# Filler, value and denominator products in four column quarters of 32, with the denominators' queries split over the quarters, in a fused attention and feed-forward layer

**Trace summary.** The page is one execution under the profiler, slowest core; times in us unless marked ns, Lnnn a source line. Parts: engine busy times, 40 slices in busy tenths (PEclk is TensorE's granted clock), DMA queues, the critical chain, the costliest instruction groups (busy, mean ns, idle before and its releaser), DMA issues.

```text
span 615.7 us, 14727 instructions; the slowest of 8 cores (611.3 to 615.7 us)
## 1 busy us (share of the span) xinstructions
PE 555.7 (90%) x5152; PEld 262.8 (43%) x5152; DVE 338.6 (55%) x659; ACT 366.9 (60%) x460; POOL 69.0 (11%) x152
## 2 busy tenths in 40 slices
PE   0787899999999999999989999999999999998693
PEld 0443454544444444444434444444444444443241
DVE  5536878865765333333432246657574856564556
ACT  2212433346777768888868776656666766576450
POOL 1301111111112121010101010010101010101014
PEclk9988999999999999999999999999999999999998
DMA  7999722250110000025051012222222262110003
GB/s 183 164 217 183 154 70 53 52 121 2 35 20 18 18 2 2 2 35 104 2 104 39 1 37 68 76 72 72 72 71 72 72 212 100 40 37 4 2 3 137
DMA packets 27434, 42.01 MB, mean 68 GB/s; under 512 B 16722, under 2 KB 16850, under 8 KB 26852
## 3 DMA queue, kind: packets, MB, share of 16 engines
q1 hardware_dynamic: 24448, 28.84, 16.1%
q0 software_dynamic: 2016, 11.03, 10.6%
q10 hardware_dynamic: 900, 1.21, 0.7%
HBM read 40.03 MB, written 8.39 MB: 79 GB/s over the span
## 4 chain that ended last, share of the span: by engine, by line
PE 74%; DVE 10%; issue 8%; ACT 5%; DMA 2%; DVEq 1%; ACTq 0%; SPq 0%
PE psF L441 41%; PE psO L564 16%; PE psS L532 11%; ACT P L689 4%; PE psS L538 4%; PE psF L442 1%; DMA QO<-x 1%; DMA tgT<-tg 1%; DVE wv L813 1%; DVE oc L871 1%; DVE VA L763 1%; DVE stats L746 1%; DVE stats L747 1%; DVE rot L784 1%; DVE QO L913 1%
## 5 line engine op out<-in xcount | busy, mean ns | idle before, releaser
L689 ACT ACTIVATE P<-psS,biasc 128x1024 bf16<-128x1024 f32 (+1 forms) x320 | 298.7, 982 | 112.9 <-PE psS L538 57.1
L441 PE MATMUL psF<-xnT,wqk 128*64 128x512 bf16 x512 | 129.6, 395 | 3.2 <-ACT xnT L613 1.4
L442 PE MATMUL psF<-xnT,wqk 128*64 128x512 bf16 x512 | 129.9, 396 | 0.0
L532 PE MATMUL psS<-QO,KT 64*128 64x512 bf16 (+3 forms) x640 | 103.5, 350 | 17.8 <-ACT P L689 16.5
L564 PE MATMUL psO<-P,VA 128*64 128x512 bf16 (+3 forms) x636 | 111.1, 348 | 0.2
L1012 POOL TENSOR_SCALAR_AFFINE_SELECT P<-P 128x256 bf16<-128x256 bf16 x128 | 53.4, 427 | 508.1 <-ACT P L689 507.9
L564 PE MATMUL psO<-P,ones 128*64 128x512 bf16 (+3 forms) x636 | 109.1, 348 | 0.0
L441 PEld LDWEIGHTS psF<-xnT,wqk 128*64 128x64 bf16 x512 | 52.0, 113 | 64.7 <-issue 30.0
L441 PE MATMUL psF<-wqk,xnT 128*64 128x512 bf16 x256 | 65.2, 381 | 5.8 <-DVE wv L813 3.8
L532 PEld LDWEIGHTS psS<-QO,KT 64*128 64x128 bf16 x640 | 28.4, 93 | 88.7 <-issue 80.0
L442 PE MATMUL psF<-wqk,xnT 128*64 128x512 bf16 x256 | 65.5, 383 | 0.0
(11 more groups left out here) (109 smaller groups left out, 643.1 us busy)
## 6 DMA issues: line engine op xcount, KB each, us to landing
wv<-x SPq DMA_DIRECT2D x12, 512.0 KB, 3.7
y<-wv SPq DMA_DIRECT2D x24, 256.0 KB, 2.1
QO<-x SPq DMA_DIRECT2D x8, 512.0 KB, 7.5
KT<-x SPq DMA_DIRECT2D x8, 512.0 KB, 6.9
wqk<-w_qk POOLq DMA_DIRECT2D x8, 512.0 KB, 21.4
wv<-w_v POOLq DMA_DIRECT2D x2, 1024.0 KB, 24.1
wqk<-w_ffT POOLq DMA_DIRECT2D x1, 2048.0 KB, 15.0
wqk<-w_o POOLq DMA_DIRECT2D x1, 2048.0 KB, 14.7
```

Of the source, the lines that this page charges most:

```text
L441: tensor.matmul(out[0:64, :], weights[:, 0:64], moving, start=start, stop=stop)
L442: return tensor.matmul(out[64:128, :], weights[:, 64:128], moving, start=start, stop=stop)
L532: mm = tensor.matmul(psS[:, lo + pre:lo + 512], KT[rows, kt:kt + 128], QO[rows, q + pre:q + 512], start=True, stop=not decay)
L689: scalar.activation(dst[:, :, pre:512], src[:, :, pre:512], AF.Exp, bias=biasc[:, 0:1], scale=0.125).then_inc(a_exp, 1)
```

**Old kernel.**

| | before |
|---|---|
| median of 3 runs (lowest to highest) | 616.89 us (616.24 to 617.92) |
| profiled execution: span of the slowest core | 615.7 us (8 cores: 611.3 to 615.7) |
| busy: TensorE / its weight loads / ScalarE / VectorE | 555.7 / 262.8 / 366.9 / 338.6 us |
| matmuls (and as many weight loads) | 5152 |
| chain that ended last: TensorE / VectorE / issue / ScalarE | 74 / 10 / 8 / 5% |
| filler matmuls of 512 columns, by operands (xnT,wqk; wqk,xnT; wv,xnT; wqk,QO) | 1024, 512, 512, 488 (two a pair) |
| matmuls of 512 columns or fewer by the values / by ones | 636 / 636 |
| mean granted clock of TensorE, the 8 cores | 0.987 to 0.990 |
| landing of the transfers x to wv (512 KB) / wv to y (256 KB) / x to QO (512 KB) | 3.7 / 2.1 / 7.5 us |

**Computes.**

```python
def reference(x, w_qkv, w_o, log_xi, weight, gate_w, lora_U, lora_V):   # x: 8 x 2048 x 1024
    xn = layernorm(x)
    # attention, 16 heads of 64
    q, k, v = heads(xn @ w_qkv)                     # 3 x (b, 16, 2048, 64)
    q, k = rotary(q), rotary(k)                     # only heads with (h % 4) >= 2
    bias = -e * |i - j| / exp(log_xi) + causal      # e = 1 only for odd heads
    attn = softmax(q @ k.T * 64 ** -0.5 + bias)
    s = (attn @ v) @ w_o
    # feed-forward with a gated low-rank part, 8 experts of rank 16
    gate = softmax(xn @ gate_w.T)
    lora = einsum('ne,eor,ner->no', gate, lora_V, einsum('nh,erh->ner', xn, lora_U))
    g = silu(xn @ weight.T + lora / 16)
    return x + s * g
```

**Patch.** Each product except the scores is issued as four matmuls of 32 weight columns instead of two of 64. A step's products by the values come first for both steps of a group, then those by ones. For the denominators (the last pair of heads excepted) quarter 64h + 32k takes head k and the half h of the queries, so that psO's second bank holds them 32 times in 256 columns; logarithm, exponential, copy and reciprocal work on 256 columns in a new tile dn. SyncE then spreads dn with six transfers of 32 or 64 rows and 256 columns over the 128 x 512 layout of oc, and normalizing waits for them (at t = 3 in the first block of queries, at t = 6 in the others). The constants of ScalarE's activations, and one of VectorE's, are immediates instead of one-column tiles.

```diff
-INV_AT = (1, 2, 3, 4)
-NORM_T = 5
+INV_AT = (1, 2)
+LAST_PAIR = 8 * NC - 1
+SPREAD = ((0, 0, 0, 32), (0, 32, 0, 64), (0, 96, 32, 32), (1, 0, 64, 32), (1, 32, 64, 64), (1, 96, 96, 32))
+
+
+def inverse_t(c):
+
+    return 2 if c else 1
+
+
+def normalize_t(c):
+
+    return 6 if c else 3
...
     oc = sbuf("oc", [128, 1024], F32)
+    dn = sbuf("dn", [128, 256], F32)
...
-        def halves(out, weights, moving, start, stop):
-
-            tensor.matmul(out[0:64, :], weights[:, 0:64], moving, start=start, stop=stop)
-            return tensor.matmul(out[64:128, :], weights[:, 64:128], moving, start=start, stop=stop)
+        def quarters(out, weights, moving, start, stop):
+
+            for lo in (0, 32, 64):
+                tensor.matmul(out[lo:lo + 32, :], weights[:, lo:lo + 32], moving, start=start, stop=stop)
+            return tensor.matmul(out[96:128, :], weights[:, 96:128], moving, start=start, stop=stop)
...
-                        mm = halves(out, wqk[:, lo:lo + 128],
+                        mm = quarters(out, wqk[:, lo:lo + 128],
                                     xnT[:, i * 4096 + dt2 * 512:i * 4096 + dt2 * 512 + 512],
                                     dt2 == 0, dt2 == DT - 1)
...
-        def attend(s):
+        def values(s):
             c, p, t = STEPS[s]
             pre = max(0, 128 * t - 512 * c)
             if t >= 4 * c:
...
             else:
                 tensor.wait_ge(a_exp, s + 1)
             home = psS if s >= NSTEP - 2 else psO
-            for bank in range(2):
-                if t == 0 and s > 0:
-                    last = NPAIR * c + p - 1
-                    if bank == 0:
-                        tensor.wait_ge(v_oc, oc_count(last))
-                    elif reciprocal_on_dve(last):
-                        tensor.wait_ge(v_oc, oc_count(last) + 1)
-                    else:
-                        tensor.wait_ge(a_den, last + 1)
+            if t == 0 and s > 0:
+                tensor.wait_ge(v_oc, oc_count(NPAIR * c + p - 1))
+            for k in range(2):
+                lo = 1024 * (s % NP) + 512 * k
+                for e in (0, 32):
+                    tensor.matmul(home[64 * k + e:64 * k + e + 32, pre:512], v_weights(t, p, k)[:, e:e + 32],
+                                  P[:, lo + pre:lo + 512],
+                                  start=(t == 0 or s == NSTEP - 2),
+                                  stop=(t == 4 * c + 3 or s == NSTEP - 3))
+
+        def denominators(s):
+            c, p, t = STEPS[s]
+            m = NPAIR * c + p
+            pre = max(0, 128 * t - 512 * c)
+            if t == 0 and s > 0:
+                if reciprocal_on_dve(m - 1):
+                    tensor.wait_ge(v_oc, oc_count(m - 1) + 1)
+                else:
+                    tensor.wait_ge(a_den, m)
+            if m == LAST_PAIR:
+                home = psS if s >= NSTEP - 2 else psO
                 for k in range(2):
                     lo = 1024 * (s % NP) + 512 * k
-                    mm = tensor.matmul(home[64 * k:64 * k + 64, 512 * bank + pre:512 * bank + 512],
-                                       v_weights(t, p, k) if bank == 0 else ones64[:],
-                                       P[:, lo + pre:lo + 512],
-                                       start=(t == 0 or s == NSTEP - 2),
-                                   stop=(t == 4 * c + 3 or s == NSTEP - 3))
+                    for e in (0, 32):
+                        mm = tensor.matmul(home[64 * k + e:64 * k + e + 32, 512 + pre:1024], ones64[:, e:e + 32],
+                                           P[:, lo + pre:lo + 512],
+                                           start=(t == 0 or s == NSTEP - 2),
+                                           stop=(t == 4 * c + 3 or s == NSTEP - 3))
+            else:
+                for h in range(2):
+                    skip = max(0, pre - 256 * h)
+                    if skip >= 256:
+                        continue
+                    for k in range(2):
+                        rows = slice(64 * h + 32 * k, 64 * h + 32 * k + 32)
+                        lo = 1024 * (s % NP) + 512 * k + 256 * h
+                        mm = tensor.matmul(psO[rows, 512 + skip:768], ones64[:, 0:32], P[:, lo + skip:lo + 256],
+                                           start=t == 0, stop=t == 4 * c + 2 * h + 1)
             mm.then_inc(pe_av, 1)
...
-            attend(s)
-            attend(s + 1)
+            values(s)
+            values(s + 1)
+            denominators(s)
+            denominators(s + 1)
...
         def log_den(m):
-            den = oc[:, 512:1024]
             scalar.wait_ge(pe_av, step_of(m // NPAIR, m % NPAIR, 4 * (m // NPAIR) + 3) + 1)
             if m >= 1:
                 scalar.wait_ge(v_norm, m)
-            scalar.activation(den, psO[:, 512:1024], AF.Ln, bias=zeroc[:, 0:1], scale=1.0).then_inc(a_den, 1)
+            scalar.activation(dn[:], psO[:, 512:768], AF.Ln, bias=0.0, scale=1.0).then_inc(a_den, 1)
 
         def inverse_den(m):
-            den = oc[:, 512:1024]
-            scalar.wait_ge(a_den, a_recs(m))
-            scalar.activation(den, den, AF.Exp, bias=zeroc[:, 0:1], scale=-1.0).then_inc(a_rec, 1)
+            scalar.wait_ge(a_den, m + 1)
+            scalar.activation(dn[:], dn[:], AF.Exp, bias=0.0, scale=-1.0).then_inc(a_rec, 1)
...
-                              bias=biasc[:, 0:1], scale=0.125).then_inc(a_exp, 1)
+                              bias=-M0, scale=0.125).then_inc(a_exp, 1)
             if t == 1 and s > 1 and not reciprocal_on_dve(NPAIR * c + p - 1):
                 log_den(NPAIR * c + p - 1)
-            if t == 3 and s > 3 and not reciprocal_on_dve(NPAIR * c + p - 1):
+            if t == inverse_t(c) and s > 3 and not reciprocal_on_dve(NPAIR * c + p - 1):
                 inverse_den(NPAIR * c + p - 1)
...
             if reciprocal_on_dve(m):
-                vector.tensor_copy(oc[:, 512:1024], psO[:, 512:1024]).then_inc(v_oc, 1)
+                vector.tensor_copy(dn[:], psO[:, 512:768]).then_inc(v_oc, 1)
 
         def reciprocals(m, part):
-            lo = 512 + 128 * part
+            lo = 128 * part
             vector.wait_ge(v_oc, oc_count(m) + 1)
-            vector.reciprocal(oc[:, lo:lo + 128], oc[:, lo:lo + 128]).then_inc(v_rec, 1)
+            vector.reciprocal(dn[:, lo:lo + 128], dn[:, lo:lo + 128]).then_inc(v_rec, 1)
 
         def normalize(m):
             lo = (m // NPAIR) * 4096 + (m % NPAIR) * 512
-            if reciprocal_on_dve(m):
-                vector.wait_ge(v_rec, 4 * (m - (8 * NC - 9)) + 4)
-            else:
-                vector.wait_ge(a_rec, a_recs(m))
-                vector.wait_ge(v_oc, oc_count(m))
+            vector.wait_ge(v_oc, oc_count(m))
+            vector.wait_ge(d_den, 96 * (m + 1))
             vector.tensor_tensor(QO[:, lo:lo + 512], oc[:, 0:512], oc[:, 512:1024],
                                  ALU.mult).then_inc(v_norm, 1)
 
...
-            if t == (NORM_T if reciprocal_on_dve(NPAIR * c + p - 1) else 4 if c else 3) and s > 3:
+            if t == normalize_t(c) and s > 3:
                 normalize(NPAIR * c + p - 1)
...
+        def spread_inverse(m):
+
+            if reciprocal_on_dve(m):
+                sync.wait_ge(v_rec, 2 * (m - (8 * NC - 9)) + 2)
+            else:
+                sync.wait_ge(a_rec, m + 1)
+            for h, to, at, rows in SPREAD:
+                sync.dma_start(oc[to:to + rows, 512 + 256 * h:768 + 256 * h],
+                               dn[at:at + rows, :]).then_inc(d_den, 16)
...
-        for s in range(NSTEP):
+        for s, (c, p, t) in enumerate(STEPS):
             if s in NORM_AT:
                 transpose_x(NORM_AT[s])
+            if t == inverse_t(c) + 1 and s > 3:
+                spread_inverse(NPAIR * c + p - 1)
```

More of the change, by code:

```diff
@@ L229, in reciprocal_on_dve @@
     return 8 * NC - 9 <= m < 8 * NC - 1
-def a_recs(m):
-    return m + 1 if m < 8 * NC - 9 else 8 * NC - 8
 def oc_count(m):
     return m + 1 + max(0, m - (8 * NC - 9))
-INV_AT = (1, 2, 3, 4)
-NORM_T = 5
+INV_AT = (1, 2)
[5 more added lines that the diff above has]
+    return 6 if c else 3
 def diag_before(c, p, t):
@@ L313, in build @@
     mvv = sbuf("mvv", [128, 16], F32)
-    biasc = sbuf("biasc", [128, 1], F32)
-    zeroc = sbuf("zeroc", [128, 1], F32)
     onec = sbuf("onec", [128, 1], F32)
@@ L383, in build @@
     d_part = [sem(f"d_part{k}") for k in range(4)]
+    d_den = sem("d_den")
     v_wm = sem("v_wm")
@@ L469, in filler @@
                         lo = 4096 * k + dt2 * 512
-                        mm = halves(out, xn_lhs(i, dt2), wv[:, lo:lo + 512],
+                        mm = quarters(out, xn_lhs(i, dt2), wv[:, lo:lo + 512],
                                     dt2 == 0, dt2 == DT - 1)
@@ L478, in filler @@
                     for dt2 in range(DT):
-                        mm = halves(out[:, 0:GU], xn_lhs(i, dt2),
+                        mm = quarters(out[:, 0:GU], xn_lhs(i, dt2),
                                     wgu[:, dt2 * GU:dt2 * GU + GU],
```

(29 more changed lines are left out.)

**Predicted.** TensorE was taken to bound the kernel where the change acts. From 616.9 us, minus 25 for denominators, plus 7 for extra instructions and stalls, gives 599; a little less if short groups stay hidden: forecast 597 us, range 584 to 616.

**After the run.** Slower: a run takes 4.4% more time than it did.

The kernel became slower: 643.55 us (median of 4 runs, 642.52 to 645.67) against 616.61 us, a ratio of 1.0441 with a 95% interval of 1.0419 to 1.0463. The profiled execution took 643.8 us and its slowest core's span is 642.0 us (8 cores: 628.9 to 642.0), at a mean granted clock of TensorE of 0.949 to 0.964; before it was 0.987 to 0.990. In some executions the cores of one die show a lower clock and take longer; the times told here leave those out, so that of the kernel with the order exchanged one execution stands, and of that with the transfers alone two.

The account below looks back on a forecast made before the run.

Parts of the forecast that it names:

- VectorE may stall and hold up psF. I allow 2 us.: First block of queries: normalizing waits for six small transfers per pair of heads while weights still load; allowed 2 us more.
- The saving of 25 us by half the denominators' columns: TensorE's products by ones: 224 pairs save 24.6 us, 32 pairs 1.7, the last pair of heads takes back 1.4; sum 25.
- Four loads and four matmuls in place of two and two, about 5 us where the columns are few: TensorE's other products: doubled instructions hidden behind 512 columns, just behind 256, not behind 128 or the gate's 136; about 5 us.
- The rival, four column tiles slower than two by 0.025 us a group, about 632 us: TensorE's some 1,590 filler and value groups stream slower as quarters, adding 40 us; slower overall was given a chance of 0.16.
- ScalarE's shorter work counts as nothing: Shorter logarithms and immediates shorten ScalarE, which has slack beside TensorE; counted as no saving.

**Why the prediction was wrong.**

The forecast was 597 us, faster, with a range up to 616; the measured 643.55 us is slower by 4.4%. **The main cause is the place of the six new transfers in SyncE's program.** They stand behind the transpose of a normalized tile of x. That transpose waits for VectorE, and the instruction of VectorE right after the one it waits for is the normalizing of the attention output, which waits for the transfers. In the first block of queries this gave four waits of VectorE of 7.2 to 9.2 us. With only the order exchanged, the transfers ahead of the transpose, and everything else of the change in place, these four were gone and the kernel took 605.8 us in one execution, 38 us less. The six transfers put alone into the kernel before at the same place, with nothing split into quarters, gave four such waits of 7.1 to 8.0 us and took 1.0973 times as long as the kernel before (1.0941 to 1.1004). A fifth wait of VectorE in that block, 5.0 us at the first pair of heads, goes only in small part back to this order: with the order exchanged it was still 3.7 us.

- *The step that failed: "VectorE may stall and hold up psF. I allow 2 us."* A stall of VectorE that holds up psF was named, but the 2 us have no working behind them, and nothing in the sum looks at what stands ahead of the transfers on SyncE's queue. From the first copy of psO to the eighth, nearly the whole first block, the kernel took 85.1 us before and 131.3 us after. Of the 46.2 us more, 36.7 are idle time of TensorE (41.5 us against 4.8) and 9.5 its busy time (89.8 us against 80.3, at a mean granted clock of 0.82 against 0.99). Five waits of TensorE for evictions, each behind one of VectorE's five, sum to 40.0 us of that idle time, where the filler waited 2.6 us before. Behind each of them the clock was at its lower level, 0.50 to 0.54 of full speed in the mean over the first 2.86 us: at 109.91 to 112.77 us four filler products, two by the values and two halved ones by ones took 2.86 us, and at 0.216 us each (0.108 for the halved) they would take 1.5.

- *It could have been read before the change.* Two timelines of the kernel before, first VectorE's and then SyncE's queue, show how close the two partners stood.

```profile
97.55 0.80 DVE L763 TENSOR_SCALAR VA<-QO,mvv 128x1024 bf16<-128x1024 f32 x1
98.27 0.68 DVE L880 TENSOR_TENSOR QO<-oc 128x512 bf16<-128x512 f32 x1
```

```profile
98.43 1.22 SPq L1038 DMA_TRANSPOSE xnT<-VA  x1
99.70 0.56 SPq L1032 DMA_DIRECT2D QO<-x  x1
```

  The write of the tile and the normalizing are neighbours on VectorE, and SyncE's transpose starts the moment the tile is there. If the normalizing is made to wait for transfers that stand behind that transpose, VectorE waits for the whole of it: 1.22 us and 0.56 us of SyncE, then the new transfers. The Trainium skill says in "DMA: Bandwidth & Descriptors", section "Anatomy of one DMA — SWDGE (gpsimd) path", that "any semaphore wait happens on the issuing sequencer before dispatch". The trace agrees, here for a queue of SyncE: an inverse that was ready at 109.36 us was sent at 122.16 us, after SyncE's wait for the tile.

- *The saving of 25 us by half the denominators' columns: right for TensorE, smaller in the span.* From the eighth copy of psO to the 31st TensorE is busy 22.1 us less than before (383.4 against 405.5 us, both at a clock of 1.00); by the prediction's prices 23.6 us of the saving fall there (203 pairs of 512 columns at 0.11 us, 23 of 384 columns at 0.054). It idles 5.25 us more in the same stretch, so that this part of the kernel is 16.9 us shorter. With the order exchanged the whole span is 12.1 us shorter than before, while waits for the transfers remain: the first block still loses 5.1 us, with a wait of TensorE of 4.0 us behind the first pair's transfers (that pair's transpose stands a step earlier than its transfers, so the exchange leaves it ahead of them), and TensorE idles 4.4 us later, while the output weights are loaded.

- *Four loads and four matmuls in place of two and two, about 5 us where the columns are few: too dear.* Four quarters of 128 columns pass in 0.06 us, and the kernel before with nothing changed but the split into quarters takes as long as ever (a ratio of 1.0011, 0.9997 to 1.0026). The sum was off besides: with 0.11 us a group in place of some 0.055, 128 groups of the gate and 31 of 128 columns by the values would cost about 9 us.

- *The rival, four column tiles slower than two by 0.025 us a group, about 632 us: wrong as a mechanism*, though its time lies nearer to the measured one. Groups of 512 columns follow at 0.22 us with quarters as with halves, and that the forecast of this rival came close is a coincidence. The low mean clock after the change, 0.949 to 0.964, isn't the quarters' doing either: with the split into quarters alone it is 0.988 to 0.991, and with the transfers alone, all products in halves, 0.956 to 0.961.

- *ScalarE's shorter work counts as nothing: nothing speaks against it, but it wasn't tested alone.* Its busy time fell from 366.9 to 319.6 us, and TensorE's waits for its exponentials only from 16.5 to 14.7 us.

**What to carry to other kernels.**

Here a transfer on SyncE's queue was issued only when everything ahead of it in SyncE's program, semaphore waits included, was done, in one pair of heads 12.8 us after its data were ready. Before a wait for such a transfer is put on another engine, look up what its queue is waiting for at that time, and whether the answer is the very engine that will wait. A cheap test of such a suspicion is to put the new transfers alone into the old kernel, from a constant to an unused tile, or to exchange two statements. And a change that shortens the busiest engine's stream is worth its columns only where nothing new holds up the eviction that the stream runs behind.

**What the runs showed of the hardware.**

- Four column quarters of 32 with different weights stream side by side at the pace of two halves of 64: 0.22 us for 512 columns, and 0.06 us for 128 against 0.05 for the halves, with four loads and four matmuls in that time.
- The transfers of dn land 1.8 us after their issue at best and 11.8 us at worst in the changed kernel. The longest wait for them fell into the load of the 2 MB of output weights, issued at 343.51 us, with the DMA engines busy to 77% and more from 345 to 361 us; that the one slowed the other wasn't tested alone. VectorE waited 10.74 us and TensorE 3.50 us (with the order exchanged 11.16 and 4.36 us at the same load):

```profile
362.92 0.69 DVE L904 TENSOR_TENSOR QO<-oc 128x512 bf16<-128x512 f32 x1 [10.74 <-DMA oc<-dn]
```

- An immediate bias instead of a one-column tile shortened the exponential of 1024 columns from 1110 to 1021 ns in the mean and that of 256 columns from 468 to 377. The Trainium skill gives about 93 ns for each such operand ("ScalarE: Activation LUTs", section "What ACT_TABLE_LOAD costs"); the differences of 89 and 91 ns here agree with it.
